# A gated recurrence: each input product of coming groups as three products over some of the steps

## The edit

Every bias and input product that is made inside the loop (64 columns) is issued as three products with the same stationary operand, over 3, 3 and 2 of the group's 8 steps: 24, 24 and 16 columns. Each has a weight load of its own. The products of a group's bank number 204 instead of 68, dealt out over the steps by the same rule. The products of the very first group, ahead of the loop, stay whole.

```diff
+    PIECES = (3, 3, 2)
...
+            def pieces(products):
+
+                cut = []
+                for to, stationary, moving, first in products:
+                    if len(moving.shape) == 2:
+                        moving = moving.rearrange("p (t b) -> p t b", b=B)
+                    t = 0
+                    for steps in PIECES:
+                        cut.append((to[:, t:t + steps, :], stationary, moving[:, t:t + steps, :], first and t == 0))
+                        t += steps
+                return cut
...
-                        first = bias_products(1 - par, (HIDDEN, CANDIDATE)) + input_products(1 - par, CANDIDATE, C)
-                        then = (bias_products(1 - par, (R, Z)) + input_products(1 - par, R, R)
-                                + input_products(1 - par, Z, Z))
+                        first = pieces(bias_products(1 - par, (HIDDEN, CANDIDATE)) + input_products(1 - par, CANDIDATE, C))
+                        then = pieces(bias_products(1 - par, (R, Z)) + input_products(1 - par, R, R)
+                                      + input_products(1 - par, Z, Z))
```

## What the kernel has to compute

```python
def step(h, x_t):
    fused = sigmoid(concatenate([x_t, h], axis=-1) @ w_W + w_b)
    hidden_state, output_state = split(fused, 2, axis=-1)
    memory_state = x_t @ wx_W + wx_b + hidden_state * (h @ wh_W + wh_b)
    h_new = output_state * h + (1.0 - output_state) * tanh(memory_state)
    return (h_new, h_new)
_, hs = scan(step, h0, swapaxes(x, 0, 1))
return x + swapaxes(hs, 0, 1)
```

## Where the time went without the edit

| | |
|---|---|
| time, median of 3 (lowest to highest) | 894.63 us (894.11 to 894.73) |
| the profiled execution's own time | 894.61 us |
| its span in the profile | 892.5 us |
| mean granted TensorE clock, share of full | 0.514 |
| TensorE matmul busy | 793.2 us (89%), 20,806 matmuls |
| TensorE weight load busy | 712.4 us (80%) |
| VectorE busy | 578.4 us (65%) |
| ScalarE busy | 390.1 us (44%) |
| chain that ended last, by engine | TensorE 62%, VectorE 16%, ScalarE 16%, issue 5%, DMA 1% |

### Its profile

One profiled execution on the slowest core, in us unless ns is written; L12 is line 12 of the kernel. 1 busy time (PEld: TensorE's weight loads), 2 busy tenths in 40 slices (PEclk: granted clock), 3 DMA queues, 4 the chain that ended last, 5 costly groups with the idle time before them and its releaser, 6 DMA issues.

```text
span 892.5 us, 50360 instructions
## 1 busy us (share of the span) xinstructions
PE 793.2 (89%) x20806; PEld 712.4 (80%) x20806; DVE 578.4 (65%) x3232; ACT 390.1 (44%) x2185; POOL 7.3 (1%) x22
## 2 busy tenths in 40 slices
PE   3889999999899999998999999989999999899997
PEld 2788888888888888888888888888888888888887
DVE  5666666666666666666666666666666666666665
ACT  3444444444444444444444444444444444444443
POOL 3000000000000000000000000000000000000000
PEclk9555555555555555555555555555555555555555
DMA  2000000000000000000000000000000000000000
GB/s 92 3 12 12 12 12 0 12 12 12 12 12 0 12 12 12 12 0 12 12 12 12 12 0 12 12 12 12 6 6 12 12 12 12 0 12 12 12 6 6
DMA packets 10231, 10.26 MB, mean 11 GB/s; under 512 B 1264, under 2 KB 9712, under 8 KB 10224
## 3 DMA queue, kind: packets, MB, share of 16 engines
q1 hardware_dynamic: 9936, 10.10, 3.5%
q10 hardware_dynamic: 288, 0.07, 0.0%
HBM read 5.97 MB, written 4.19 MB: 11 GB/s over the span
## 4 chain that ended last, share of the span: by engine, by line
PE 62%; DVE 16%; ACT 16%; issue 5%; DMA 1%; SPq 0%; ACTq 0%; DVEq 0%
PE bank_r L476 30%; PE bank_z L476 18%; DVE highs L373 15%; PE bank_c L488 14%; ACT bank_mix L279 10%; ACT bank_mix L283 6%; DMA wi<-w_input 1%; DVE wi L357 0%; DVE tops L313 0%; PE bank_c L435 0%; PE bank_z L435 0%; PE bank_r L435 0%; SPq L183 0%; ACT wi L258 0%; SPq L174 0%
## 5 line engine op out<-in xcount | busy, mean ns | idle before, releaser
L476 PEld LDWEIGHTS bank_r<-highs,ws 128*128 128x128 f16 x4096 | 148.8, 105 | 161.6 <-DVE highs L373 161.6
L476 PE MATMUL bank_r<-highs,ws 128*128 128x8 f16 x4096 | 192.2, 171 | 81.3 <-DVE highs L373 38.5
L368 DVE TENSOR_TENSOR_SCAN bank_memory<-reset_row,bank_c 128x48 f32<-128x48 f32 x512 | 134.0, 262 | 184.2 <-ACT reset_row L275 184.1
L373 DVE TENSOR_TENSOR_SCAN highs<-bank_mix,carry 128x48 f16<-128x48 f32 x512 | 131.3, 257 | 120.1 <-ACT bank_mix L283 120.1
L299 ACT ACTIVATE carry<-carry 128x16 f32<-128x16 f32 x512 | 116.3, 227 | 204.4 <-DVE carry L375 198.7
L476 PE MATMUL bank_z<-highs,ws 128*128 128x8 f16 x4096 | 181.5, 168 | 0.0
L275 ACT ACTIVATE reset_row<-bank_r 128x16 f32<-128x16 f32 x512 | 98.2, 192 | 162.7 <-PE bank_r L476 162.7
L476 PEld LDWEIGHTS bank_z<-highs,ws 128*128 128x128 f16 x4096 | 148.7, 104 | 0.0
L279 ACT ACTIVATE bank_mix<-bank_z 128x16 f32<-128x16 f32 x512 | 86.0, 168 | 120.1 <-PE bank_z L476 120.1
L476 PE MATMUL bank_r<-pairs,ws 128*128 128x8 f16 x2048 | 138.5, 173 | 0.0
L488 PE MATMUL bank_c<-pairs,ws 128*128 128x16 f16 x2048 | 137.0, 188 | 0.0
(11 more groups left out here) (71 smaller groups left out, 700.9 us busy)
## 6 DMA issues: line engine op xcount, KB each, us to landing
X<-x SPq DMA_DIRECT2D x33, 128.0 KB, 2.1
y<-X SPq DMA_DIRECT2D x32, 128.0 KB, 1.7
ws<-w_state SPq DMA_DIRECT2D x2, 384.0 KB, 3.6
wi<-w_input SPq DMA_DIRECT2D x2, 384.0 KB, 5.9
bias<-bias ACTq DMA_DIRECT2D x1, 64.0 KB, 4.1
h_sb<-h ACTq DMA_DIRECT2D x1, 8.0 KB, 3.5
```

What stands on the lines that cost most here:

```text
L368: nc.vector.tensor_tensor_scan(memory, reset_row[:, :], memory_sums(par, sg), 0.0, ALU.mult, ALU.add).then_inc(memory_ready, 1)
L373: nc.vector.tensor_tensor_scan(highs[:, new, :], mix_row, carry[:, q, :], 0.0, ALU.mult, ALU.add).then_inc(high_ready, 1)
L476: last = nc.tensor.matmul(step_sums(gate, par, sg, o), weights(ws, part, kc, gate, o), half_columns(half, q, kc), start=False, stop=True, ...
```

## On the chip

New time over old: 1.2157, so slower.

The changed kernel took 1,087.71 us (median of 6, 1,080.59 to 1,091.13) against 894.50 us (median of 6) for the kernel before: 1.2157 times as long, interval 1.2138 to 1.2176. That is 193 us more, in a kernel whose steps look just like those of before.

A forecast was written before the change was run, and what follows sets the result against it. The prediction took the recurrence, with TensorE waiting for VectorE's new state, to bound each 1.70 us step. With nothing removed or added on that path, and perhaps a few microseconds from strided hidden sums, it forecast 895 us, range 882 to 908.

The forecast's parts named there:

- nothing removed, nothing added: Sum on the path setting a step's end: the cut changes nothing there, though strided hidden sums may add a few microseconds.
- the recurrence sets a step's length and the input products have slack: In each 1.70 us step, TensorE waits for VectorE's new state; input products only use that slack of 0.78 us.
- The pace of the pieces: Input products on TensorE: 27 ns each, taken as the floor for 24 and 16 columns too, as an estimate.
- 0.13 us was forecast: Slack left in steps with 24 pieces, which were to need 0.65 us of 0.78 us.
- cutting costs nothing within a step: Cut products in a step were to need 0.65 or 0.71 us, both under the slack of 0.78 us.
- the clock stays at its lower level: TensorE's clock over the run: low held likelier, at two to one; the higher level would give about 884 us.
- A row that the prediction misread: TensorE busy 3.76 of 4 us at 0.50, hardly less than 3.77 us at 1.00; used as ground for the low clock.
- The way to the slower side that it named: TensorE never resting, pairs sustained at 30 ns: fuller steps need 0.79 us, 0.02 to 0.04 us more a step, 905 to 915 us.

## Review

### Why the prediction was wrong

**The main cause.** TensorE's loop body grew from 1,315 to 1,859 instructions. From where it starts in the program it touches nine blocks of 256 instructions, and TensorE's side keeps eight. So at each of the 31 returns to the loop's start its block is gone. TensorE stops for about 3.6 us, stops again for about 2.4 us after 22 matmuls where the next block begins, and then fetches all along: 287 packets of instructions where there were 4. The profile of the changed kernel has 183.5 us of TensorE waiting for "issue" (time in which it waits for nothing that the profile shows), of 193 us that it is slower. With 80 instructions more ahead of the same loop (the 20 Z input products that stand ahead of it cut too), so that it touches eight blocks, it took 895.09 us, 1.0007 times the kernel before. With the bias products left whole, 64 instructions fewer in the body, it took 895.38 us; with 8 fewer, 1,089.75 us.

The Trainium skill, page "Runtime: NRT & Kernel Launch", section "Instruction fetch mechanics", says that TensorE has 128 KiB of instruction memory, 2,048 instructions, filled as a FIFO in blocks of 16 KiB, and that a taken branch whose target isn't in the current window of two pages waits for a fetch of it. The runs here agree on the blocks and on the fetch: 4.70 MB in 287 packets is 16.4 KB a packet, a shift of 272 instructions, 16 more than a block, moved the second stall by 8 pairs, and eight blocks is the bound. But a body of 1,859 is below 2,048 and yet wasn't held, since it is whole blocks that count. The same section also calls the memory two blocks only. For TensorE the runs show otherwise: the kernel before, whose body lies in six blocks, moved 4 packets in all, and the changed one with its loop 80 instructions later, in eight blocks, moved 7, none of them after the first pass.

**The step that failed** is the sum: "nothing removed, nothing added" on the path that sets the end. It costed the added pairs as work in a step, and left out that they are also code in a loop; the runs showed 193 us in its place. The body was there to be counted: 32 state products and 25.5 pieces a step over 16 steps are 920 pairs, 1,840 instructions. Nothing in the profile of before told of the limit, as its loop was held; the 4 packets in its instruction queue over 32 passes were the only sign that code is fetched and kept.

**What the prediction had right, step by step:**
- That the recurrence sets a step's length and the input products have slack: away from the returns, steps are 1.70 us in the changed kernel too (404.23 to 405.93).
- The pace of the pieces, 27 ns each, as an estimate from the 8-column products: 24 pieces last 0.79 us less about 0.18 us for one, over 23 intervals, 26.5 ns. At that pace they leave about 0.15 us of the step, where 0.13 us was forecast.
- That cutting costs nothing within a step: with the stalls gone the ratio is 1.0007 (0.9998 to 1.0017), although TensorE has 29,550 matmuls in place of 20,806.
- That the clock stays at its lower level (0.50, 1.2 GHz). With the stalls gone, the windows of that kernel (stretch, us, busy and count by engine, granted clock, DMA share, GB/s) show TensorE busy in every microsecond, and the clock still at 0.50:

```profile
400.00:420.00 20.00, 20.00 (x680) 19.47 (x678) 13.14 (x75) 8.86 (x50) 0.00 (x0) 0.50 0.04 13
```

That trace has the clock at 0.50 from 23.5 us on. In five of this kernel's ten executions the mean granted clock reads 1.00 where the others have 0.51. They took 894.74 to 895.70 us, the others 894.78 to 895.99 us, so the time doesn't hang on what is read there.

**A row that the prediction misread.** It compared a stretch of the kernel before, 32 to 36 us at 0.50, with one from 16 to 20 us as at the higher level. But that trace has no record of the clock ahead of 20.7 us, and the profile shows 1.00 where it has none. The 64-column products tell the pace:

```profile
18.76 0.83 PE L435 MATMUL bank_z<-xsplit,wi 128*128 128x64 bf16 x12
...
21.94 0.40 PE L435 MATMUL bank_c<-xsplit,wi 128*128 128x64 bf16 x8
```

Less 0.24 us for one, the 12 at 18.76 go at 54 ns each, about the 50 ns that they take at 0.50; less 0.19 us for one, the 8 at 21.94 go at 30 ns. So the stretch from 16 to 20 us most likely ran at 1.2 GHz and came before the rise. The low clock was forecast rightly, and this row was no ground for it.

**The way to the slower side that it named** was wrong in kind and in size: a pace of 30 ns with a never-resting engine, 905 to 915 us. With the loop moved by 80 instructions the engine never rests either, and it lost nothing by it (895.09 us). The range, 882 to 908 us, held only outcomes in which a step gets a little longer or shorter, and nearly all of the 193 us came at the returns from one pass to the next and just behind them.

**What stays open.** With the loop moved by 272 instructions the kernel took 1,110.23 us in its one run, 22 us more than unmoved; its steps away from the returns lost 18 us where they lost 7 us unmoved, and why is not known. With 64 steps in the body, the stall right at a return was about 1 us where it was mostly over 3 us in the others. And every kernel here marks its loop with `hint_back_edge=True`, which puts a branch prefetch hint into each pass; no run shows what the stalls are without it.

### What to carry to other kernels

Before adding instructions to a loop, count the instructions of its body on that engine, two for each matmul, and the blocks of 256 that it touches from where it starts. On TensorE nine blocks where eight are held cost 6 us for each return (twelve blocks 5 us, thirty blocks 3.6 us), and a few instructions more or less, or some ahead of the loop, decide. In a profile the marks are "issue" waits just after the loop's return and at one fixed place in the code, a loop branch of microseconds where it is 0.22 us when the code is held, and an instruction queue whose packets grow with the passes.

### What the runs showed of the hardware

- Code that runs straight on is fetched with little loss: in the changed kernel one 16.4 KB packet starts about every 3.75 us (the median), and its steps away from the returns lost 7 us in all. With 64 steps in the body 239 packets were fetched, and 9 of the 34 us lie away from the returns. Where TensorE still waited for VectorE in its steps (whole products, 32 steps in the body), the steps away from the returns lost nothing: 0.2 us or less over 481 steps. A long body with few returns (929.4 us) is far better than a short one just too large (1,087.71 us), and a held one (895.09 us) better than both.
- A never-resting TensorE did no harm: 680 matmuls in 20.00 us, 29.4 ns each on the mean, with the engine shown busy throughout, in a kernel of 895.09 us.
- A profile shows a granted clock of 1.00 where its trace has no record of it. The run with whole products and 32 steps in the body has no such record at all, and eight 64-column products take 0.59 us there even at 21.80 us, as they do at 0.50 in the kernel before (402.74).
- Doubling the code of a loop without changing one matmul cost 76 us (894.5 to 970.39 us).
